# Two residual graph blocks on one core: constants awaited at their first use, zero matmuls at the head, and a new order of the work on every engine

**Profile.** The page is one execution under the profiler, slowest core; times in us unless marked ns, Lnnn a source line. Parts: engine busy times, 40 slices in busy tenths (PEclk is TensorE's granted clock), DMA queues, the critical chain, the costliest instruction groups (busy, mean ns, idle before and its releaser), DMA issues.

```text
span 2535.8 us, 85263 instructions
## 1 busy us (share of the span) xinstructions
PE 2461.4 (97%) x26624; PEld 2301.1 (91%) x26624; DVE 2034.1 (80%) x7516; ACT 1599.0 (63%) x5532; POOL 891.8 (35%) x1038
## 2 busy tenths in 40 slices
PE   4899999999999999999999999999999999999996
PEld 4799999999999999999999999999999999999985
DVE  4778878878888788788788788788788788788774
ACT  5466567566566566566666666666666666666653
POOL 0133333333333433433433333333333333333333
PEclk9999999999999999999999999999999999999998
DMA  5777677677677777777777777777777777777762
GB/s 177 214 225 217 201 228 216 201 227 215 204 224 216 206 220 215 211 215 217 212 215 216 214 212 215 217 210 217 217 210 214 221 210 211 224 210 208 222 189 71
DMA packets 373447, 531.45 MB, mean 210 GB/s; under 512 B 107408, under 2 KB 299408, under 8 KB 373392
## 3 DMA queue, kind: packets, MB, share of 16 engines
q1 hardware_dynamic: 372528, 529.96, 70.9%
q10 hardware_dynamic: 864, 0.79, 0.1%
HBM read 304.09 MB, written 226.49 MB: 209 GB/s over the span
## 4 chain that ended last, share of the span: by engine, by line
PE 92%; DMA 3%; SPq 1%; DVE 1%; ACT 1%; issue 1%; POOL 1%; POOLq 0%; DVEq 0%; ACTq 0%
PE ps L973 24%; PE ps L975 23%; PE ps L974 23%; PE ps L1062 8%; PE ps L1081 6%; PE ps L1023 4%; PE ps L1036 4%; DMA probsT<-probs_area 1%; SPq L383 1%; DMA o<-o_area 1%; SPq L325 0%; DMA probs_area<-scored 0%; ACT scored L606 0%; DMA ln<-in_ln 0%; DVE scored L767 0%
## 5 line engine op out<-in xcount | busy, mean ns | idle before, releaser
L973 PE MATMUL ps<-hT_hi,w_lo 128*128 128x256 f32 x2304 | 659.0, 286 | 5.4 <-POOL hT_lo L539 5.1
L975 PE MATMUL ps<-hT_hi,w_hi 128*128 128x256 f32 x2304 | 644.6, 280 | 0.0
L974 PE MATMUL ps<-hT_lo,w_hi 128*128 128x256 f32 x2304 | 644.4, 280 | 0.0
L626 ACT ACTIVATE nT<-ps 128x512 f32<-128x512 f32 x384 | 229.9, 599 | 636.9 <-PE ps L975 635.3
L606 ACT ACTIVATE scored<-scored,neg_max 128x128 f32<-128x128 f32 x1536 | 593.9, 389 | 20.0 <-DVE inv_sum L780 15.1
L973 PEld LDWEIGHTS ps<-hT_hi,w_lo 128*128 128x128 f32 x2304 | 432.9, 188 | 23.0 <-issue 6.5
L974 PEld LDWEIGHTS ps<-hT_lo,w_hi 128*128 128x128 f32 x2304 | 434.0, 188 | 0.4
L975 PEld LDWEIGHTS ps<-hT_hi,w_hi 128*128 128x128 f32 x2304 | 433.2, 188 | 0.0
L756 DVE CUSTOM_DVE_ANT_0 scored<-ps,bias 128x128 f32<-128x128 f32 x1536 | 352.8, 285 | 60.5 <-issue 42.3
L973 PE MATMUL ps<-xT_hi,w_lo 128*128 128x256 f32 x1152 | 344.9, 299 | 31.5 <-POOL xT_lo L507 31.5
L975 PE MATMUL ps<-xT_hi,w_hi 128*128 128x256 f32 x1152 | 326.8, 284 | 0.0
(11 more groups left out here) (97 smaller groups left out, 5575.3 us busy)
## 6 DMA issues: line engine op xcount, KB each, us to landing
probs_area<-scored SPq DMA_DIRECT2D x512, 192.0 KB, 3.1
probsT<-probs_area SPq DMA_DIRECT2D x128, 768.0 KB, 5.2
xT_raw<-in_xT SPq DMA_DIRECT2D x64, 384.0 KB, 5.9
o_area<-turned SPq DMA_DIRECT2D x512, 48.0 KB, 1.7
o<-o_area SPq DMA_DIRECT2D x128, 192.0 KB, 3.1
x_nat<-in_x SPq DMA_DIRECT2D x64, 384.0 KB, 5.9
x1T_area<-turned SPq DMA_DIRECT2D x256, 96.0 KB, 2.6
x1T<-x1T_area SPq DMA_DIRECT2D x64, 384.0 KB, 3.1
```

Of the source, the lines that this page charges most:

```text
L626: nc.scalar.activation(nT[:, p].rearrange("p b s n -> p s b n"), ps[tile][:, :].rearrange("p (s b n) -> p s b n", s=2, b=G), ACT.Identity) ...
L973: nc.tensor.matmul(out_, a_lo, b_hi, start=start, stop=False)
L974: nc.tensor.matmul(out_, a_hi, b_lo, start=False, stop=False)
L975: return nc.tensor.matmul(out_, a_hi, b_hi, start=False, stop=stop)
```

**Starting point.**

- measured time, median of 3: 2534.44 us (2534.28 to 2536.55)
- profiled execution, its own time: 2537.5 us, span 2535.8 us
- busy: PE, PEld, DVE, ACT, POOL: 97%, 91%, 80%, 63%, 35% of the span
- DMA: 531.45 MB, mean 210 GB/s
- first matmul starts: 23.97 us
- PE busy in 20:40, 40:60, 60:80 us: 13.84, 14.15, 11.49 us
- all waits of PE between 140 and 2470 us: 2.0 + 1.5 + 0.8 + 0.7 + 0.3 us
- PE busy in 2500:2520 and 2520:2536 us: 14.74 and 1.37 us, granted clock 0.76 and 0.61

**Reference program.**

```python
def gnn0(x, adj):                       # 12 heads of 32
    q, k, v = heads(x @ Wq + bq), heads(x @ Wk + bk), heads(x @ Wv + bv)
    s = q @ k.T / sqrt(32) + beta * adj
    s = where(adj > 0, s, -9e15)
    return merge(softmax(s) @ v)
def gnn1(h, adj):
    for l in range(2):
        m_left, m_right = h @ W_left[l].T, h @ W_right[l].T
        u_left, u_right = h @ m_left.T / sqrt(384), h @ m_right.T / sqrt(384)
        u = u_left * triu(adj, 0) + u_right * triu(adj, 1).T
        att = exp(u) * adj
        att = att / (att.sum(2) + 1e-10)
        ctx = att @ (h @ W_lin[l].T + b_lin[l])
        h = relu((ctx - mean) / (std + 1e-3) * ln_a[l] + ln_b[l])
    return h
x1 = layernorm(x + gnn0(x, adj))
out = layernorm(x1 + gnn1(x1, adj))
```

**Modification.** GpSimd no longer waits for the last constants (blin, ln0, ln1) before its first piece; the pieces that use them wait for them. VectorE splits group 0's rows before it makes any low part of the weights. TensorE runs 12 matmuls on a zeroed tile before its first real work. ScalarE rectifies h1 in place first and then rounds its high part per graph, and GpSimd subtracts per graph. The lists of all engines get another order, partly with pieces moved to the neighbouring step, and the PSUM banks are dealt out anew. On the DMA queue load_x, load_adj0, load_adj1 of layer 1 and keep_x1 stand at other places. The number of real matmuls, the bytes moved and the arithmetic stay, but for the activation that makes h1's high part: it now copies the rectified h1 instead of rectifying y once more.

```diff
 NBANKS = 8
+WARM = 12
...
 BANK_TILES = [
-    [Tile("scores", (1,), 1), Tile("scores", (0,), 0)],
-    [Tile("scores", (1,), 1), Tile("ctx", (1, 1), 5), Tile("scores", (0,), 0)],
+    [Tile("scores", (1,), 1), Tile("hlin", (1, 0), 5), Tile("qk", (1,), 0), Tile("scores", (0,), 0)],
     [Tile("scores", (1,), 1), Tile("qk", (2,), 0), Tile("scores", (0,), 0)],
     [Tile("scores", (1,), 1), Tile("ctx", (1, 0), 5), Tile("scores", (0,), 0)],
-    [Tile("hlin", (1, 0), 5), Tile("qk", (0,), 0), Tile("hlin", (0, 1), 3), Tile("ctx", (0, 1), 3), Tile("v",
-     (1,), 0)],
-    [Tile("n", (0, 2), 3), Tile("hlin", (0, 0), 3), Tile("n", (1, 0), 4), Tile("n", (1, 2), 4), Tile("u",
-     (1,), 4)],
-    [Tile("n", (0, 1), 3), Tile("hlin", (1, 1), 5), Tile("u", (0,), 3), Tile("ctx", (0, 0), 3), Tile("oT",
-     (1,), 1)],
-    [Tile("n", (0, 0), 3), Tile("qk", (1,), 0), Tile("oT", (0,), 1), Tile("n", (1, 1), 4), Tile("v", (0,),
-     0)],
+    [Tile("scores", (1,), 1), Tile("ctx", (1, 1), 5), Tile("scores", (0,), 0), Tile("ctx", (0, 1), 3)],
+    [Tile("v", (0,), 1), Tile("n", (0, 0), 3), Tile("n", (0, 2), 3), Tile("hlin", (0, 0), 3), Tile("n", (1,
+     0), 4)],
+    [Tile("oT", (1,), 2), Tile("n", (0, 1), 3), Tile("hlin", (1, 1), 5), Tile("u", (0,), 3), Tile("n", (1, 1),
+     4)],
+    [Tile("u", (1,), 5), Tile("qk", (0,), 0), Tile("hlin", (0, 1), 3), Tile("ctx", (0, 0), 3)],
+    [Tile("n", (1, 2), 5), Tile("v", (1,), 1), Tile("oT", (0,), 1)],
 ]
 
 
@@ -241,9 +240,9 @@
         inv1_ready = [events(f"inv1_ready{l}", 1) for l in range(L)]
         y_ready = [events(f"y_ready{l}", G) for l in range(L)]
         y_turned = events("y_turned", G)
...
-        h1T_hi_ready = events("h1T_hi_ready", FB)
+        h1T_hi_ready = events("h1T_hi_ready", G)
         h1T_ready = events("h1T_ready", 1)
-        h1T_split = events("h1T_split", 1)
+        h1T_split = events("h1T_split", G)
...
                 if ahead: load_xT(ahead)
                 if ahead: more_weights(ahead, 0)
-                if leaving: keep_x1(leaving)
                 if leaving: load_adj1(leaving, 0)
+                if behind: load_x(behind)
+                if ahead: load_adj0(ahead)
                 if behind: park_o(behind, 1)
                 if last: park_y(last)
                 if behind: fetch_o(behind, 1)
                 if now: park_probs(now, 0)
-                if ahead: load_adj0(ahead)
                 if last: fetch_y(last)
                 if gone: store(gone)
-                if last: load_adj1(last, 1)
                 if now: fetch_probs(now, 0)
                 if behind: park_x1(behind)
                 if now: park_probs(now, 1)
@@ -471,8 +470,9 @@
                 if now: park_o(now, 0)
                 if now: fetch_probs(now, 1)
                 if now: fetch_o(now, 0)
+                if behind: keep_x1(behind)
+                if last: load_adj1(last, 1)
                 if past: load_x1(past)
-                if now: load_x(now)
 
...
+            nc.gpsimd.memset(rolled[:], 0.0).then_inc(zeros_set, 1)
...
-            pool.wait_ge(consts_loaded, 48)
...
-            def h1_low(g):
-                pool.wait_ge(h1T_ready.sem, g.value(h1T_ready, 1))
-                for f in range(FB):
-                    last = nc.gpsimd.tensor_tensor(
-                        hT_lo[1][:, f].rearrange("p (b a q) -> p a b q", b=G, a=NQ), h1T[:, :, :, f],
-                        hT_hi[1][:, f].rearrange("p (b a q) -> p a b q", b=G, a=NQ).bitcast(F32), ALU.subtract)
-                last.then_inc(h1T_split.sem, 1)
+            def h1_low(g, b):
+                pool.wait_ge(h1T_hi_ready.sem, g.value(h1T_hi_ready, b + 1))
+                cols = slice(b * N, (b + 1) * N)
+                nc.gpsimd.tensor_tensor(hT_lo[1][:, :, cols].rearrange("p f (a q) -> p a f q", q=SQ), h1T[:, :, b],
+                                        hT_hi[1][:, :, cols].rearrange("p f (a q) -> p a f q", q=SQ).bitcast(F32),
+                                        ALU.subtract).then_inc(h1T_split.sem, 1)
 
             def affine(g, b):
                 pool.wait_ge(y_ready[L - 1].sem, g.value(y_ready[L - 1], b + 1))
 
-                if not g.first:
+                if g.first:
+                    pool.wait_ge(consts_loaded, 48)
...
                 if leaving: x1T_low(leaving, 0)
                 if last: std1_power(last, 0)
                 if leaving: x1T_low(leaving, 1)
+                if past: gates(past, 1)
+                if gone: rstd2_power(gone)
                 if ahead: split_x(ahead)
-                if gone: rstd2_power(gone)
+                if behind: rstd0_power(behind)
+                if last: h1_low(last, 0)
+                if last: h1_low(last, 1)
                 if leaving: gates(leaving, 0)
-                if behind: rstd0_power(behind)
-                if last: gates(last, 1)
-                if last: h1_low(last)
                 if past: std1_power(past, 1)
                 if past: affine(past, 0)
                 if past: affine(past, 1)
...
-            def h1_high(g):
+            def relu_h1(g):
                 act.wait_ge(yT_moved.sem, g.value(yT_moved, 16))
-
                 if g.first:
                     act.wait_ge(consts_loaded, 48)
-                else:
-                    act.wait_ge(u_done[1].sem, g.value(u_done[1], 0))
-                    act.wait_ge(hlin_done[1].sem, g.value(hlin_done[1], 0))
                 for f in range(FB):
-                    nc.scalar.activation(hT_hi[1][:, f].rearrange("p (b a q) -> p a b q", b=G, a=NQ),
-                                         h1T[:, :, :, f], ACT.Relu, bias=ln0[:, 1, f:f + 1],
-                                         scale=ln0[:, 0, f:f + 1]).then_inc(h1T_hi_ready.sem, 1)
-
-            def relu_h1(g):
-                for f in range(FB):
-                    act.wait_ge(h1T_hi_ready.sem, g.value(h1T_hi_ready, f + 1))
                     last = nc.scalar.activation(h1T[:, :, :, f], h1T[:, :, :, f], ACT.Relu,
                                                 bias=ln0[:, 1, f:f + 1], scale=ln0[:, 0, f:f + 1])
                 last.then_inc(h1T_ready.sem, 1)
 
+            def h1_high(g):
+                act.wait_ge(h1T_ready.sem, g.value(h1T_ready, 1))
+
+                if not g.first:
+                    act.wait_ge(u_done[1].sem, g.value(u_done[1], 0))
+                    act.wait_ge(hlin_done[1].sem, g.value(hlin_done[1], 0))
+                for b in range(G):
+                    cols = slice(b * N, (b + 1) * N)
+                    nc.scalar.activation(hT_hi[1][:, :, cols].rearrange("p f (a q) -> p a f q", q=SQ), h1T[:, :, b],
+                                         ACT.Identity).then_inc(h1T_hi_ready.sem, 1)
+
             def body(ahead, now, behind, leaving, last, past, gone):
-                if past: relu_h1(past)
-                if now: copy_qk(now, 1)
-                if now: more_weights(now, 1)
-                if gone: make_z(gone, 1, 0)
-                if gone: make_z(gone, 1, 1)
-                if now: copy_qk(now, 2)
-                if now: more_weights(now, 2)
-                if last: exp_gates(last, 0)
-                if past: copy_n(past, 1, 0)
-                if past: copy_n(past, 1, 1)
-                if leaving: x1T_high(leaving, 0)
                 if last: make_z(last, 0, 0)
                 if last: make_z(last, 0, 1)
+                if past: copy_n(past, 1, 1)
+                if past: copy_n(past, 1, 2)
                 if leaving: x1T_high(leaving, 1)
-                if past: copy_n(past, 1, 2)
                 if now: exp_scores(now, 0, 0)
                 if now: exp_scores(now, 0, 1)
                 if now: exp_scores(now, 0, 2)
                 if leaving: copy_n(leaving, 0, 0)
+                if past: exp_gates(past, 1)
                 if leaving: copy_n(leaving, 0, 1)
-                if past: exp_gates(past, 1)
                 if leaving: copy_n(leaving, 0, 2)
                 if now: exp_scores(now, 1, 0)
                 if now: exp_scores(now, 1, 1)
+                if now: exp_scores(now, 1, 2)
+                if last: relu_h1(last)
                 if ahead: copy_qk(ahead, 0)
                 if ahead: more_weights(ahead, 0)
-                if now: exp_scores(now, 1, 2)
+                if past: make_z(past, 1, 0)
                 if last: h1_high(last)
+                if ahead: copy_qk(ahead, 1)
+                if ahead: more_weights(ahead, 1)
+                if ahead: copy_qk(ahead, 2)
+                if ahead: more_weights(ahead, 2)
+                if past: make_z(past, 1, 1)
+                if leaving: exp_gates(leaving, 0)
+                if last: copy_n(last, 1, 0)
+                if behind: x1T_high(behind, 0)
...
                 if g.first:
-                    w_low((CHUNKS_QK, CHUNKS1)[part], (CHUNKS1, CHUNKS)[part])
+                    w_low((0, CHUNKS1)[part], (CHUNKS1, CHUNKS)[part])
                     if part == 0:
                         dve.wait_ge(consts0_loaded, 48)
```

(86 more changed lines are left out.)

**Effect.** About level: a run takes 0.23% less time than it did.

| | before | after |
|---|---|---|
| median of 13 runs | 2535.73 us (2533.68 to 2537.4) | 2529.49 us (2526.94 to 2531.93) |
| ratio | 1 | 0.9977, 95% interval 0.9968 to 0.9985 |
| span of the profiled execution | 2535.8 us | 2528.8 us |

A forecast was written before the change was run, and what follows sets the result against it. The prediction took TensorE to bound the steady part, leaving gains at head and end: 2534.4 - 5.7 (head) - 0.8 (end) = 2527.9 us, taken as 2527.5 for a little less low-clock time. Range 2517 to 2544 us.

The forecast's parts named there:

- Bound by TensorE in between: Steady part: PE busy 40.00 of 40 us at full granted clock, so a new order can win almost nothing there.
- What sets group 0's chain: Head: scores need the bias, whose adj lands at 22.29 us whatever the order; 12 low parts follow on VectorE.
- the size of the head's gain: Head: bias done about 24.5 us, low parts end near 30.5, exponentials begin near 31.4, 5.7 us earlier.
- nothing was charged for the new order at the head: Head: group 0's chain carries the whole 5.7 us on until TensorE is full, with no loss deducted.
- The 0.4 us that it added for less time at the low clock: Whole kernel: a little less low-clock time, so 2527.5 us is taken instead of the sum 2527.9.
- The end: Last group's h1 roundings, rectifying and subtractions: chain falls from 4.4 to 3.6 us, 0.8 less.
- The zero matmuls: Head: the 12 zero matmuls end before anything waits for them and qk is off the path; counted 0.
- The danger in the steady steps: Steady steps: split_x's wait for make_v could cost TensorE 0.3 us in each of 57, 17 us; slower by over 0.2%: 0.21.

**Why the prediction held, and where two of its steps missed.**

**The main cause.** GpSimd waited for the last three constants before its first piece, although nothing needs them until much later. GpSimd's first piece subtracts the low part of group 0's rows, so the first projection started at 23.97 us, ScalarE rounded the last 12 weight chunks between late copies of qk, and the first exponential of group 0 came at 37.14 us. With only this wait moved to its first use, in an otherwise unchanged kernel, the exponential came at 29.39 us and the time fell by the ratio 0.9973 (0.9963 to 0.9984), as much as with the whole change (0.9977, 0.9968 to 0.9985). With the whole change but this wait kept, the ratio was 1.0 (0.999 to 1.0009). So the moved wait is the gain, and the new order, the new banks, the zero matmuls and the new h1 pieces add up to nothing measurable: with the wait kept, one trace had them 2.4 us behind the old kernel at the first gated u of a first layer and 2.6 us ahead at the end of the span.

**Bound by TensorE in between, so that a head start is carried to the end.** The prediction said so, and it held: 38.19 us a step before and 38.17 after, over 53 steps. With the wait alone moved the shift was 7.6 us at the first turn of the probabilities, 7.5 where the first u of a first layer is gated and 7.6 at the end of the span. The sum is not always so plain: with adj of group 0 loaded ahead of the weights in the changed kernel, 2.6 us won at the turn were 5.4 at the gated u and 7.1 at the end, and the growth up to the gated u went with a higher granted clock (1.00 against 0.86 in the stretch before it).

**What sets group 0's chain.** The prediction named the bias, held by adj's landing near 22.3 us, and the 12 low parts behind it on VectorE, and not the projection that starts so much earlier. That held: the projection now starts at 10.55 us, 13.4 us earlier, and the first exponential only 7.5 us earlier. With adj loaded ahead of the weights the exponential moved on to 26.44 us and the ratio to 0.9941 (0.9925 to 0.9958).

**First step that missed: the size of the head's gain.** The prediction put the first exponential at 31.4 us, 5.7 earlier; it came at 29.63, 7.5 earlier. Its sum had the bias done at 24.5 us, from the old length of 1.69 us for the first of its two instructions; the low parts behind it started at 23.04. The old length was itself caused by the late subtraction: before, GpSimd subtracted from 22.02 to 23.82 us, and VectorE's instruction, started at 22.29, ended at 23.98. After, with GpSimd done since 7.15 us, the same instruction took 0.29 us. With the wait put back into the changed kernel the subtraction ran from 21.72 to 23.52 us, and the instruction, started at 21.98, took 1.69 us again. This agrees with the Trainium skill, "SBUF — State Buffer", section "SBUF: two separate sides", by which VectorE and GpSimd share one pair of ports as an exclusive lock: a VectorE instruction in a two-port mode, or one with two SBUF inputs against a GpSimd one that reads SBUF, is blocked for the whole GpSimd instruction if that started first. The rows do not name the mode of the bias instruction. The low parts then ran at 0.47 us each and not at 0.50: 1.4 us of the miss come from the bias, 0.4 from them.

**Second step that missed: nothing was charged for the new order at the head.** The prediction let the whole shift pass on. That VectorE's split of the next group's rows must now wait for a v which TensorE makes later it named only as a danger for the steady steps. It cost nothing there, but it did in group 0's own step: the split of group 1's rows waits for v of group 0's second graph, which TensorE now makes behind the scores, and the first turn stands behind that split. The split waited 1.69 us, and of the 7.5 us only 5.5 were left at the turn. With the split moved behind the turn, in this one step, the turn started at 34.49 instead of 36.37 us and the first gated u 2.0 us earlier. The two misses nearly cancel, which is why 5.7 was so near the 5.5 to 5.9 us that the traces show. That is luck: the total, 6.9 us forecast and 6.2 measured, was right for a sum whose parts were not. The 0.4 us that it added for less time at the low clock found nothing to rest on either: the mean granted clock was 0.989 in the trace after and 0.992 before.

**The end.** The prediction took 0.8 us off the chain from the landing of the last h1T to the first matmul on it. The traces show 5.37 before and 4.63 us after: 0.7. With the old pieces put back into the changed kernel it was 5.83 us.

**The zero matmuls.** The prediction counted 0. Without them the ratio was 0.9981 (0.9971 to 0.999), the first gated u came 0.9 us and the end of the trace 0.4 us later; a value of 1 or 2 us is not excluded.

**The danger in the steady steps.** The prediction feared that the split's wait for v would hold TensorE up by 0.3 us in every step, which would have made the kernel slower. It did not come: between 140 and 2450 us TensorE waited 2.0 us in all, once, for DMA, and that at 2428 us, where the pipeline drains.

**What to carry to other kernels.**

In a kernel whose busiest engine is saturated, look for time at the head: follow the first unit of work back, and ask of each wait whether its own instruction needs it or only some later one in the same list. A wait that guards constants belongs at their first use. When a list is put in a new order, check the first step apart from the steady one: a piece for the next group that waits harmlessly in the steady state can stand in front of the only chain there is at the head.

**What the runs showed of the hardware.**

- A VectorE instruction that started 0.27 us after a GpSimd subtraction of 1.80 us took 1.69 us, and 0.29 us without one beside it. A duration read from a row can hold a wait for the neighbour, so it should be compared with the same instruction elsewhere: the 64 of this kind took 251 ns at least, 294 in the median and 1685 at most. With the wait moved in the old order, two VectorE subtractions with two SBUF inputs took 2.50 us beside GpSimd's and 1.03 without it. Not every VectorE instruction suffers: in the changed kernel the 1.77-us turn that started at 36.37 us and a GpSimd subtraction ran side by side, and neither was longer than elsewhere (1.77 to 1.78 and 1.80 to 1.81 us at the head of these traces).

```profile
36.53 1.81 POOL L507 TENSOR_TENSOR xT_lo<-xT_raw,xT_hi 128x768 fp32r<-128x768 f32 x1 [29.38 <-DVE xT_hi L725]
```

- TensorE's granted clock fell after it had idled and rose again under work. In the changed kernel PE was mostly idle from 76 us on, first waiting 1.75 us for VectorE and then 4.76 us for a DMA; the granted clock was 0.80 from 78 to 80 us and 0.50 from 80 to 88, and it rose between 88 and 90, with PE busy since 83.95. The stretch from 83.95 us took 19.44 us. With adj loaded first the same two waits were 0.56 and 2.60 us, the clock was 1.00 from 76 us on, and the stretch took 16.97. The windows of the changed kernel:

```profile
76.00:78.00 2.00, 0.49 (x3) 0.18 (x1) 2.00 (x21) 0.00 (x0) 0.00 (x0) 1.00 1.01 246
78.00:80.00 2.00, 0.95 (x24) 0.79 (x24) 0.59 (x2) 0.00 (x0) 0.00 (x0) 0.80 0.84 258
80.00:82.00 2.00, 0.00 (x0) 0.00 (x0) 0.00 (x0) 1.19 (x4) 0.59 (x1) 0.50 1.00 272
82.00:84.00 2.00, 0.05 (x4) 0.08 (x8) 0.00 (x0) 2.00 (x13) 1.36 (x2) 0.50 0.90 329
```

- At the low level (1.2 GHz) matmuls of 256 columns started 0.21 us apart, at the high one (2.4 GHz) 0.12 us. By the Trainium skill, "TensorE: Matmul & The Clock Gate", section "Wait — 56ns, not 53.3ns?", the estimate for matmuls back to back is 256 / 1.2 = 213 ns and 256 / 2.4 + 2.5 = 109 ns. The low level agrees; the high one is measured 0.01 us longer, with fp32r operands and a weight load before each matmul.
- In the drain such a fall came in one trace and not in another of nearly the same kernel: after a wait of 2.0 us for DMA the changed kernel had 0.66 granted from 2430 to 2435 us, and the same kernel with GpSimd's early wait put back kept 1.00 after a like wait of 1.6 us. From the start of the last group's low part of xT to the last first-layer context it took 2481.08 - 2367.69 = 113.4 us with the fall and 2485.58 - 2374.54 = 111.0 us without. Whether the kernel or the execution decides on such a fall is not shown by one trace of each. A difference of some 2 us between two spans is therefore better read from starts at the head, ahead of the drain.
